# Turning a tile's own rows feature-major with DMAs in place of TensorE products, in a four-layer graph network

## The chip, the cores and the metric

The kernel runs on one core of a Trainium2 chip. The metric is the device time of one execution in microseconds (us), the median of several runs.

## The reference, cut to what matters

6250 nodes with 256 features each, and 106250 directed edges sorted by destination. Four layers, each of which takes the mean of the features of a node's neighbours, projects it with one 256x256 matrix, projects the node's own features with a second one, and adds both and a bias:

```python
def _sage_conv(x, src, dst, Wl, bl, Wr, num_nodes):
    msg = x[src]
    agg = jax.ops.segment_sum(msg, dst, num_segments=num_nodes)
    deg = jax.ops.segment_sum(jnp.ones((src.shape[0],), x.dtype), dst, num_segments=num_nodes)
    mean = agg / jnp.maximum(deg, 1.0)[:, None]
    return jnp.einsum('nd,od->no', mean, Wl) + bl + jnp.einsum('nd,od->no', x, Wr)
```

Layer 0 takes a normalised, scaled and rectified input, and its output is added to the input and normalised again. Layers 1 and 2 are rectified. Layer 3 is added to the output of layer 0 and normalised. `einsum('nd,od->no', x, Wr)` is the projection of the node's own features, which this change is about: TensorE contracts over the partitions, so the own rows (nodes on partitions) must be turned so that features lie on partitions.

## The kernel before, in words

Nodes lie in NT = 49 tiles of 128. Features are held in SBUF in two float16 parts, high and low (`hp`, [128, 2, 49, 2, 256]), for the current layer and the next; a copy of each tile goes to HBM (`h_dram[layer]`, rows of 512 float16 numbers, 1 KB).

**Two ways of summing neighbours.** The first 30 tiles (DT) are "dense": they form 15 strips of 256 destination nodes. For each strip a matrix of edge counts `a_sb` [128, 49, 256] is multiplied with all 49 source tiles, 4 matmuls of 256 columns for each (`aggregate`, L691). The counts are built in layer 0 (`count` L601, `keep` L612) and stored to HBM, 3.1 MB for a strip (`store_a` L962); layers 1 to 3 load them again, one strip ahead (`load_a` L971, when the strip before begins). The last 19 tiles (GT) are "gathered": 327 chunks (CH) of 128 edges. For each, POOL issues an indirect DMA that fetches 128 source rows of 1 KB from `h_dram` into one of 16 buffers (`msg`, RING = 16, L820), DVE makes a 0/1 matrix (L833), and PE multiplies them, 4 to 8 matmuls of some 70 columns (`add_chunk`, L679). POOL may begin a layer only when all the tiles of the layer before are stored (it waits on `h_out`).

**The order.** A layer has SLOTS = 15 x 49 = 735 slots. In slot i of strip s PE aggregates one source tile for that strip; everything else hangs on slot numbers, and every engine's instruction stream is written out in slot order. Chunk c is at the slot `chunk_slot`: from slot 92 in layer 0 and from slot 36 in layers 1 to 3, up to slot 713 in all (about one chunk in two slots). The two projections of a destination tile are a "job" (`Job`, `jobs_of`): 49 a layer, n counts them over all layers, at least 9 slots apart, but the last two of a layer 4 apart. The last two have slots 739 and 743, that is, they lie in the first slots of the next layer; the first two of layers 1 to 3 have slots 54 and 63.

**A job before the change:**
- 8 slots ahead, `turn` (L640): PE multiplies the tile's own rows, 4 blocks of 128x128 (2 parts by 2 halves of the features), with the identity, into `ps_root` (PSUM).
- 5 slots ahead, ACT copies `ps_root` to `root_t`, one of two buffers (L755).
- at the slot, `project` (L660): PE waits for `y_done` of the job before, then 6 matmuls of 256 columns for the neighbours into `ps_proj[:, 0]` and 6 for the own rows into `ps_proj[:, 1]`.
- from 4 slots behind on, DVE: two scaled sums out of PSUM (L851 and L857, the latter raises `y_done`), in layers 0 and 3 also the residual (L864) and normalisation, then the two parts of the next layer's features (L892 or L889, L897).
- 16 slots behind, SP stores the tile (`store`, L987 and L990). In layers 0 and 3 SP also loads the residual rows 6 slots ahead of the job (`load_res`, L981).

SP issues all DMAs other than the gathers, in one queue and in this order: `store_a` or `load_a`, `load_w`, `store`, `load_res`. A wait on SP holds up what is behind it.

**The start.** `Prep` normalises the input, makes the index tables and scales the weights; its late parts run in strip 1 of layer 0. SP's stream reaches the slots of that strip only when the weights of the last layers are stored (`store_weights` waits on `w_lo`, raised last in slot 31 of strip 1). POOL's gathers wait for the same. The first job is at slot 85, the first chunk at slot 92.

Of the kernel before, what the change touches and what calls it, by code (L numbers as in the profile page):

```python
# [9 lines left out]
P = 128  # L10
# [87 lines left out]
class Shared:  # L98


    def __init__(self, mem):
        self.ident = mem.sb("ident", [P, P])
        self.ident16 = mem.sb("ident16", [P, P], F16)
# [301 lines left out]
CHUNKS_FROM, CHUNKS_TO = [NT + 43] + [36] * (LAYERS - 1), SLOTS - 22  # L405
TURN_AT, ROOT_AT, Y_AT, SQRT_AT = -8, -5, 4, 10
# [14 lines left out]
def chunk_slot(layer, c):  # L421

    return CHUNKS_FROM[layer] + c * (CHUNKS_TO - CHUNKS_FROM[layer]) // CH
# [38 lines left out]
JOB_AT = {job.slot: job for job in JOBS}  # L462
FINISHED = [[job.tile for job in JOBS[layer * NT:(layer + 1) * NT]] for layer in range(LAYERS)]
# [10 lines left out]
assert len(JOB_AT) == len(JOBS)  # L474
# [19 lines left out]
def chunks_at(layer, slot):  # L494

    first = max((slot - CHUNKS_FROM[layer]) * CH // (CHUNKS_TO - CHUNKS_FROM[layer]) - 2, 0)
    return [c for c in range(first, min(first + 6, CH)) if chunk_slot(layer, c) == slot]
# [17 lines left out]
class Fast:  # L515
# [10 lines left out]
    def __init__(self, nc, mem, shared, x, out):  # L526
# [19 lines left out]
        self.root_t = sb("f_root_t", [P, 2, 2, KH, P], F16)  # L546
# [12 lines left out]
        self.ps_root = ps("f_ps_root", [P, 2, KH, P])  # L559
        self.ps_proj = ps("f_ps_proj", [P, 2, D])  # L560
# [16 lines left out]
        self.turned = sem("f_turned")  # L577
        self.root_out = sem("f_root_out")
# [53 lines left out]
    def tensor(self, pe, prep):  # L632
        nc, sh = self.nc, self.sh

        def turn(job):

            wait(pe, self.root_out, job.n)
            for k in range(KH):
                for part in range(2):
                    last = nc.tensor.matmul(self.ps_root[:, part, k, :],  # L640
                                            self.hp[:, job.layer % 2, job.tile, part, k * P:(k + 1) * P],
                                            sh.ident16[:], start=True, stop=True)
            last.then_inc(self.turned, 1)

        def project(job):
# [9 lines left out]
            for side, own in enumerate((sums, self.root_t[:, job.even])):  # L655
                if side == 1:
                    pe.wait_ge(self.root_out, job.n + 1)
                for i, (part, w_part) in enumerate(PRODUCTS):
                    for k in range(KH):
                        last = nc.tensor.matmul(self.ps_proj[:, side, :], own[:, part, k, :],  # L660
# [38 lines left out]
        def body(strip):  # L699
            layer = strip.layer  # L700
            for i in range(NT):
                slot = strip.s * NT + i
                now = layer * SLOTS + slot
                if now - TURN_AT in JOB_AT:
                    turn(JOB_AT[now - TURN_AT])
# [34 lines left out]
        for now in range(LAYERS * SLOTS, LAYERS * SLOTS + TAIL):  # L740
            if now - TURN_AT in JOB_AT:
                turn(JOB_AT[now - TURN_AT])
# [83 lines left out]
    def vector(self, dve, prep):  # L826
# [9 lines left out]
        def finish(job):  # L836
# [8 lines left out]
            def neighbours():  # L845
# [5 lines left out]
                nc.vector.scalar_tensor_tensor(out=y, in0=self.ps_proj[:, 0, :],  # L851
# [3 lines left out]
            def own():  # L855
                dve.wait_ge(self.y_part, n + 1)
                nc.vector.scalar_tensor_tensor(out=y, in0=self.ps_proj[:, 1, :],  # L857
# [99 lines left out]
    def sync(self, sp, prep):  # L957
# [73 lines left out]
class Prep:  # L1031
# [4 lines left out]
    def __init__(self, nc, mem, shared, fast, x, heads, edges, chunks, plan, starts, weights, vectors):  # L1036
# [610 lines left out]
```

## Time and profile before

| | us |
|---|---|
| median of 3 runs | 2015.1 (2012.94 to 2015.92) |
| the profiled execution | 2018.2 |
| its span, first to last instruction | 2016.4 |
| TensorE's granted clock, mean | 0.988 |
| PE / DVE / ACT / POOL busy | 1903.1 / 1044.4 / 472.1 / 1321.4 |
| DMA moved | 420.68 MB, 209 GB/s on the mean |

PE is TensorE's matmul side, PEld its weight loads (which run beside the matmuls), DVE VectorE, ACT ScalarE, POOL GpSimd, SP the engine that issues the plain DMAs. The time of an execution is a little more than its span (2018.2 and 2016.4). In the list of groups, a row has a line of the kernel, an engine, what is written from what, the shape and the count, then busy time, mean ns of one, and the engine's idle time before it with what ended it. In the timelines a row is: start, duration, engine, line, what, count, and in brackets the idle time before it.

### The profile page before, as it was taken

What the parts mean: (1) busy time and instruction counts of PE and PEld (TensorE: products, weight loads), DVE (VectorE), ACT (ScalarE), POOL (GpSimd) and SP (SyncE); (2) the same over time, 40 slices, a digit from 0 to 9 for tenths busy, and PEclk for the clock granted to TensorE, in tenths of its full rate; (3) what the DMA queues carried; (4) which work ended last, traced back from release to release, by engine and by line L of the source; (5) the groups of instructions that cost most, each with busy time, mean ns of one, the idle gap of its engine ahead of it and who ended that gap; (6) DMA issues with size and microseconds to landing.
All of it is one profiled execution on the core that took longest, in us unless ns stands there. A gap on an engine that the chain in (4) does not pass through costs nothing.

```text
span 2016.4 us, 54165 instructions
## 1 busy us (share of the span) xinstructions
PE 1903.1 (94%) x22424; PEld 1708.0 (85%) x22424; DVE 1044.4 (52%) x3838; ACT 472.1 (23%) x949; POOL 1321.4 (66%) x1358
## 2 busy tenths in 40 slices
PE   1588999999999999999999999999999999999997
PEld 0257999999999889999999889999999898999996
DVE  6867878888885233343343243343333244454444
ACT  3753545555552010010011011010011011111111
POOL 4215777777771677777772677777772777777770
PEclk9988999999999999999999999999999999999999
DMA  9636666676764566665671576676671577677671
GB/s 297 141 128 235 196 238 222 194 258 200 245 223 143 180 235 203 239 246 193 240 250 54 178 249 218 211 249 219 212 251 52 193 249 248 214 264 248 219 264 47
DMA packets 141698, 420.68 MB, mean 209 GB/s; under 512 B 28144, under 2 KB 91376, under 8 KB 134288
## 3 DMA queue, kind: packets, MB, share of 16 engines
q1 hardware_dynamic: 71664, 237.53, 31.6%
q0 software_dynamic: 69792, 179.65, 30.3%
q8 instruction: 184, 3.01, 0.6%
q14 instruction: 58, 0.48, 0.1%
HBM read 322.90 MB, written 87.75 MB: 204 GB/s over the span
## 4 chain that ended last, share of the span: by engine, by line
PE 88%; DMA 5%; DVE 3%; ACT 2%; POOL 1%; issue 1%; SPq 0%; DVEq 0%; POOLq 0%
PE f_ps_agg L691 60%; PE f_ps_proj L660 12%; PE f_ps_gather L679 9%; PE f_ps_build L601 4%; DMA f_msg<-f_h_dram,chunk_src 3%; PE f_ps_root L640 2%; DMA f_hp<-f_res 1%; DMA f_res<-f_x_dram 1%; POOL f_a L1202 1%; ACT f_a L612 1%; POOL f_msg L820 1%; ACT f_hp L1299 1%; DVE f_hot_key L624 1%; PE f_ps_gather L1251 0%; DVE f_hot_lo L627 0%
## 5 line engine op out<-in xcount | busy, mean ns | idle before, releaser
L820 POOL DMA_INDIRECT f_msg<-f_h_dram,chunk_src x1308 | 1280.2, 979 | 583.2 <-issue 283.3
L691 PE MATMUL f_ps_agg<-f_a,f_hp 128*128 128x256 f16 x11760 | 1530.5, 273 | 0.6 <-ACT f_a L612 0.6
L691 PEld LDWEIGHTS f_ps_agg<-f_a,f_hp 128*128 128x128 f16 x11760 | 1051.9, 97 | 103.0 <-ACT f_a L612 1.0
L833 DVE TENSOR_SCALAR f_hot_dst<-iota,chunk_dst 128x82 f16<-128x82 f16 (+38 forms) x1308 | 330.4, 266 | 312.4 <-PE f_ps_gather L679 306.2
L679 PE MATMUL f_ps_gather<-f_hot_dst,f_msg 128*128 128x83 f16 (+40 forms) x6432 | 396.9, 187 | 22.7 <-DMA f_msg<-f_h_dram,chunk_src 22.7
L679 PEld LDWEIGHTS f_ps_gather<-f_hot_dst,f_msg 128*128 128x128 f16 x6432 | 358.5, 97 | 48.9 <-issue 24.6
L612 ACT ACTIVATE f_a<-f_ps_build 128x392 f16<-128x392 f32 x480 | 234.8, 497 | 228.4 <-PE f_ps_build L601 217.2
L851 DVE SCALAR_TENSOR_TENSOR f_y<-f_ps_proj,f_c_sum,vec 128x256 f32<-128x256 f32 x196 | 94.4, 482 | 335.2 <-PE f_ps_proj L660 335.2
L755 ACT ACTIVATE f_root_t<-f_ps_root 128x512 f16<-128x512 f32 x196 | 116.5, 594 | 566.7 <-PE f_ps_root L640 566.7
L601 PE MATMUL f_ps_build<-f_hot_key,f_hot_lo 128*128 128x196 f16 x960 | 198.9, 263 | 21.1 <-ACT f_a L612 14.2
L624 DVE TENSOR_TENSOR f_hot_key<-iota_wide,key_t 128x392 f16<-128x392 f16 x480 | 169.7, 354 | 27.0 <-PE f_ps_build L601 25.5
L660 PE MATMUL f_ps_proj<-f_w,f_root_t 128*128 128x256 f16 x1176 | 162.0, 274 | 0.0
L768 ACT ACTIVATE f_sums_t<-f_ps_agg 128x512 f16<-128x512 f32 x60 | 35.8, 597 | 463.2 <-PE f_ps_agg L691 463.2
L627 DVE TENSOR_TENSOR f_hot_lo<-iota_wide,lo_t 128x256 f16<-128x256 f16 x480 | 136.1, 284 | 0.0
L601 PEld LDWEIGHTS f_ps_build<-f_hot_key,f_hot_lo 128*128 128x128 f16 x960 | 90.2, 100 | 50.9 <-ACT f_a L612 32.5
L660 PEld LDWEIGHTS f_ps_proj<-f_w,f_root_t 128*128 128x128 f16 x1176 | 115.9, 99 | 14.2
L660 PE MATMUL f_ps_proj<-f_w,f_sums_t 128*128 128x256 f16 x720 | 100.4, 276 | 4.4 <-DVE f_y L857 2.3
L857 DVE SCALAR_TENSOR_TENSOR f_y<-f_ps_proj,f_c_root,f_y 128x256 f32<-128x256 f32 x196 | 94.0, 480 | 2.6
L917 DVE SCALAR_TENSOR_TENSOR f_sums_t<-f_ps_agg,f_sums_t 128x512 f16<-128x512 f32 x60 | 41.4, 690 | 100.1 <-ACT f_sums_t L768 100.1
L660 PEld LDWEIGHTS f_ps_proj<-f_w,f_sums_t 128*128 128x128 f16 x720 | 70.8, 99 | 15.2 <-DVE f_y L857 2.9
L640 PE MATMUL f_ps_root<-ident,f_hp 128*128 128x128 f16 x784 | 75.7, 219 | 0.0
L759 ACT ACTIVATE f_dev_rstd<-f_mv,eps 128x1 f32<-128x1 f32 x98 | 28.6, 292 | 190.5 <-DVE f_mv L873 190.1
(120 smaller groups left out, 700.7 us busy)
## 6 DMA issues: line engine op xcount, KB each, us to landing
f_a<-f_a_dram SPq DMA_DIRECT2D x39, 3136.0 KB
f_a_dram<-f_a SPq DMA_DIRECT2D x15, 3136.0 KB, 11.6
f_msg<-f_h_dram,chunk_src POOLq DMA_INDIRECT x1308
f_h_dram<-f_hp SPq DMA_DIRECT2D x147, 128.0 KB
f_hp<-in_x_dram SPq DMA_DIRECT2D x7, 896.0 KB, 15.3
f_hp<-f_res POOLq DMA_DIRECT2D x7, 896.0 KB, 12.2
f_h_dram<-f_hp SPq DMA_DIRECT2D x7, 896.0 KB
f_res<-in_x_dram SPq DMA_DIRECT2D x49, 128.0 KB
```

The costliest lines, as they stand in the source:

```text
L601: self.nc.tensor.matmul(self.ps_build[:, g // 2 % 2, (g % 2) * KW:(g % 2 + 1) * KW], self.hot_lo[:, n // BATCH % HOTS, :, g % BATCH], self ...
L612: self.nc.scalar.activation(self.a_sb[:, strip.slot, :, 2 * GD * j:2 * GD * (j + 1)], self.ps_build[:, j % 2, 0:2 * KW].rearrange("p (d h) ...
L624: nc.vector.tensor_tensor(self.hot_key[:, slot], sh.iota_wide[:], sh.key_t[:, n:n + BATCH].unsqueeze(1).to_broadcast([P, KW, BATCH]), ALU. ...
L627: nc.vector.tensor_tensor(self.hot_lo[:, slot], sh.iota_wide[:, 0:P], sh.lo_t[:, n:n + BATCH].unsqueeze(1).to_broadcast([P, P, BATCH]), AL ...
L640: last = nc.tensor.matmul(self.ps_root[:, part, k, :], self.hp[:, job.layer % 2, job.tile, part, k * P:(k + 1) * P], sh.ident16[:], start= ...
L660: last = nc.tensor.matmul(self.ps_proj[:, side, :], own[:, part, k, :], self.w[:, job.layer % 2, w_part, side, k, :], start=(i == 0 and k ...
L679: last = nc.tensor.matmul(self.ps_gather[:, (layer * PAIRS + p) % 2, k, a:b], self.msg[:, m % RING, part * D + k * P:part * D + (k + 1) * ...
L691: last = nc.tensor.matmul(self.ps_agg[:, strip.slot, k, :], self.hp[:, strip.layer % 2, h, part, k * P:(k + 1) * P], self.a_sb[:, strip.sl ...
L755: nc.scalar.activation(self.root_t[:, job.even], self.ps_root[:], ACT.Copy).then_inc(self.root_out, 1)
L820: pool.indirect_dma_start(out=self.msg[:, m % RING, :], out_offset=None, in_=self.h_dram[layer], in_offset=bass.IndirectOffsetOnAxis(ap=sh ...
L833: nc.vector.tensor_scalar(self.hot_dst[:, m % HOT_RING, 0:CHUNK_WIDTH[c]], sh.iota[:, 0:CHUNK_WIDTH[c]], sh.chunk_dst[:, c:c + 1], None, A ...
L851: nc.vector.scalar_tensor_tensor(out=y, in0=self.ps_proj[:, 0, :], scalar=self.c_sum[:, layer, job.tile:job.tile + 1], in1=vec[:, layer, : ...
```

## The change

The own rows of a job are turned by a transposing DMA that SP issues from `h_dram` (128 rows of 512 float16 numbers) into one of three `root_t` buffers (ROOTS = 3), laid out [128 features, 4 blocks, 128 nodes]. PE's four matmuls with the identity and ACT's copy go. The DMA of job n is at the slot `turn_slot(n)`: 2 slots behind job n-3, which frees the buffer, or at slot 34 + order in a layer (NT + 28 + order in layer 0), whichever is later. SP waits in it for job n-3's projection, for the first of a layer for `h_out`, and for the very first for `total_ready` (raised in slot 27 of strip 1). The PSUM bank that is freed gives `ps_proj` a second buffer, so `project` waits for the job before the last. In layers 1 to 3 the chunks lie in slots 44 to 718, not 36 to 713; the gathered jobs move with them (49 jobs a layer as before, the last two still at 739 and 743). Some small tables of `Prep` move into `sums_t`, and the identity in float16 goes.

```diff
-CHUNKS_FROM, CHUNKS_TO = [NT + 43] + [36] * (LAYERS - 1), SLOTS - 22
-TURN_AT, ROOT_AT, Y_AT, SQRT_AT = -8, -5, 4, 10
+CHUNKS_FROM, CHUNKS_TO = [NT + 43] + [44] * (LAYERS - 1), [SLOTS - 22] + [SLOTS - 17] * (LAYERS - 1)
+TURN_FIRST, TURN_FROM, TURN_AFTER, Y_AT, SQRT_AT = NT + 28, 34, 2, 4, 10
+ROOTS = 3
...
+def turn_slot(n):
+
+    layer, order = JOBS[n].layer, JOBS[n].order
+    free = JOBS[n - ROOTS].slot + TURN_AFTER if n >= ROOTS else 0
+    return max(free, layer * SLOTS + (TURN_FROM if layer else TURN_FIRST) + order)
+
+
+TURN_AT = {turn_slot(n): JOBS[n] for n in range(len(JOBS))}
...
-        self.root_t = sb("f_root_t", [P, 2, 2, KH, P], F16)
+        self.root_t = sb("f_root_t", [P, ROOTS, 2, KH, P], F16)
...
-        self.ps_root = ps("f_ps_root", [P, 2, KH, P])
-        self.ps_proj = ps("f_ps_proj", [P, 2, D])
+        self.ps_proj = ps("f_ps_proj", [P, 2, 2, D])
...
-        def turn(job):
-
-            wait(pe, self.root_out, job.n)
-            for k in range(KH):
-                for part in range(2):
-                    last = nc.tensor.matmul(self.ps_root[:, part, k, :],
-                                            self.hp[:, job.layer % 2, job.tile, part, k * P:(k + 1) * P],
-                                            sh.ident16[:], start=True, stop=True)
-            last.then_inc(self.turned, 1)
...
-            wait(pe, self.y_done, job.n)
+            wait(pe, self.y_done, job.n - 1)
...
-                    pe.wait_ge(self.root_out, job.n + 1)
+                    pe.wait_ge(self.root_in[job.n % ROOTS], 16 * (job.n // ROOTS + 1))
...
-            if now - ROOT_AT in JOB_AT:
-                job = JOB_AT[now - ROOT_AT]
-                act.wait_ge(self.turned, job.n + 1)
-                wait(act, self.proj_done, job.n - 1)
-                nc.scalar.activation(self.root_t[:, job.even], self.ps_root[:], ACT.Copy).then_inc(self.root_out, 1)
...
+        def turn(job):
+
+            if job.n == 0:
+                sp.wait_ge(prep.total_ready, 1)
+            if job.order == 0:
+                sp.wait_ge(self.h_out, 16 * (NT // PT + NT * job.layer))
+            wait(sp, self.proj_done, job.n - ROOTS + 1)
+            sp.dma_start_transpose(self.root_t[:, job.n % ROOTS].rearrange("p c k n -> p (c k) n"),
+                                   self.h_dram[job.layer][job.tile * P:(job.tile + 1) * P, :]
+                                   ).then_inc(self.root_in[job.n % ROOTS], 16)
+
         def jobs(now):
+            if now in TURN_AT:
+                turn(TURN_AT[now])
             if now - STORE_AT in JOB_AT:
                 store(JOB_AT[now - STORE_AT])
```

## Rows read from the trace of the kernel before

**Rows 1.** The page: PE, and the 40 slices of the span.
```profile
PE 1903.1 (94%) x22424; PEld 1708.0 (85%) x22424; DVE 1044.4 (52%) x3838; ACT 472.1 (23%) x949; POOL 1321.4 (66%) x1358
...
POOL 4215777777771677777772677777772777777770
```
**Rows 2.** The page: the chain that ended last, by engine.
```profile
PE 88%; DMA 5%; DVE 3%; ACT 2%; POOL 1%; issue 1%; SPq 0%; DVEq 0%; POOLq 0%
```
**Rows 3.** The page: groups by line, gathers and turning products.
```profile
L820 POOL DMA_INDIRECT f_msg<-f_h_dram,chunk_src x1308 | 1280.2, 979 | 583.2 <-issue 283.3
...
L755 ACT ACTIVATE f_root_t<-f_ps_root 128x512 f16<-128x512 f32 x196 | 116.5, 594 | 566.7 <-PE f_ps_root L640 566.7
...
L640 PE MATMUL f_ps_root<-ident,f_hp 128*128 128x128 f16 x784 | 75.7, 219 | 0.0
```
**Rows 4.** Windows (PE, PEld, DVE, ACT, POOL busy; clock; DMA share; GB/s): layer 0, layer 2.
```profile
180.00:640.00 460.00, 459.50 (x5602) 422.07 (x5601) 375.16 (x1560) 233.46 (x499) 332.43 (x317) 0.99 0.67 222
...
1250.00:1530.00 280.00, 280.00 (x3453) 254.46 (x3452) 106.81 (x360) 28.61 (x49) 208.49 (x219) 1.00 0.64 223
```
**Rows 5.** Timeline of POOL: gathers where layers 2 and 3 begin.
```profile
1072.31 0.95 POOL L820 DMA_INDIRECT f_msg<-f_h_dram,chunk_src  x1 [0.30 <-PE f_ps_gather L679]
1112.97 0.95 POOL L820 DMA_INDIRECT f_msg<-f_h_dram,chunk_src  x1 [39.70 <-DMA f_h_dram<-f_hp]
1114.22 0.95 POOL L820 DMA_INDIRECT f_msg<-f_h_dram,chunk_src  x1 [0.30 <-issue]
...
1561.47 0.94 POOL L820 DMA_INDIRECT f_msg<-f_h_dram,chunk_src  x1 [36.52 <-DMA f_h_dram<-f_hp]
```
**Rows 6.** Timeline of PE: last chunk and last jobs of a layer, next first chunk.
```profile
1088.07 0.25 PE L679 MATMUL f_ps_gather<-f_hot_dst,f_msg 128*128 128x25 f16 x4
...
1120.72 0.24 PE L679 MATMUL f_ps_gather<-f_hot_dst,f_msg 128*128 128x1 f16 x4
...
1536.56 0.25 PE L679 MATMUL f_ps_gather<-f_hot_dst,f_msg 128*128 128x25 f16 x4
...
1541.46 0.39 PE L640 MATMUL f_ps_root<-ident,f_hp 128*128 128x128 f16 x4
1541.68 4.09 PE L691 MATMUL f_ps_agg<-f_a,f_hp 128*128 128x256 f16 x36
...
1556.11 0.82 PE L660 MATMUL f_ps_proj<-f_w,f_sums_t 128*128 128x256 f16 x6
...
1557.41 11.95 PE L691 MATMUL f_ps_agg<-f_a,f_hp 128*128 128x256 f16 x108
1569.20 0.24 PE L679 MATMUL f_ps_gather<-f_hot_dst,f_msg 128*128 128x1 f16 x4
```
**Rows 7.** Timeline of PE: two waits of layer 2 for a gather.
```profile
1136.51 0.31 PE L679 MATMUL f_ps_gather<-f_hot_dst,f_msg 128*128 128x83 f16 x4 [2.06 <-DMA f_msg<-f_h_dram,chunk_src]
...
1171.81 0.35 PE L679 MATMUL f_ps_gather<-f_hot_dst,f_msg 128*128 128x52 f16 x8 [0.92 <-DMA f_msg<-f_h_dram,chunk_src]
```
**Rows 8.** The chain in order of time (start, us): one gather of layer 2.
```profile
1160.69 10.99 DMA f_msg<-f_h_dram,chunk_src
```
**Rows 9.** Windows, columns as in rows 4: between and during a load of counts.
```profile
1208.00:1221.00 13.00, 13.00 (x186) 11.88 (x183) 2.99 (x11) 0.00 (x0) 9.95 (x11) 1.00 0.40 113
1221.00:1233.00 12.00, 12.00 (x141) 10.93 (x140) 4.74 (x15) 2.31 (x5) 8.95 (x11) 1.00 0.95 362
```
**Rows 10.** The page: the software DMA queue (packets, MB, share of 16 engines).
```profile
q0 software_dynamic: 69792, 179.65, 30.3%
```
**Rows 11.** The residual tile `f_res`: its DMAs' time from issue to landing.
```profile
DMA to landing us min/median/max: 4.7/11.0/14.7
```
**Rows 12.** Timeline of SP, where the slots of strip 1, layer 0, are reached.
```profile
165.16 0.43 SPq L962 DMA_DIRECT2D f_a_dram<-f_a  x1
165.64 3.50 SPq L981 DMA_DIRECT2D f_res<-in_x_dram  x3
```
**Rows 13.** Timeline of DVE at the same place.
```profile
180.95 0.43 DVE L864 TENSOR_TENSOR f_y<-f_y,f_res 128x256 f32<-128x256 f32 x1 [11.09 <-DMA f_res<-in_x_dram]
```
**Rows 14.** Timeline of PE at the same place.
```profile
166.20 0.82 PE L660 MATMUL f_ps_proj<-f_w,f_root_t 128*128 128x256 f16 x6
...
177.12 0.24 PE L679 MATMUL f_ps_gather<-f_hot_dst,f_msg 128*128 128x1 f16 x4 [6.48 <-DMA f_msg<-f_h_dram,chunk_src]
...
179.70 0.25 PE L679 MATMUL f_ps_gather<-f_hot_dst,f_msg 128*128 128x9 f16 x4 [1.13 <-DMA f_msg<-f_h_dram,chunk_src]
...
181.63 1.49 PE L660 MATMUL f_ps_proj<-f_w,f_sums_t 128*128 128x256 f16 x6
```

More of the change, by code:

```diff
@@ L421, in chunk_slot @@
 def chunk_slot(layer, c):
-    return CHUNKS_FROM[layer] + c * (CHUNKS_TO - CHUNKS_FROM[layer]) // CH
+    return CHUNKS_FROM[layer] + c * (CHUNKS_TO[layer] - CHUNKS_FROM[layer]) // CH
 class Job:
@@ L473 @@
 TAIL = max(JOB_AT) - LAYERS * SLOTS + 24
-assert len(JOB_AT) == len(JOBS)
+assert len(JOB_AT) == len(JOBS) == len(TURN_AT)
+assert all(slot < job.slot for slot, job in TURN_AT.items())
 assert all(JOBS[layer * NT + PAIR_JOBS[layer][p] - 1].slot - layer * SLOTS < slot
@@ L494, in chunks_at @@
 def chunks_at(layer, slot):
-    first = max((slot - CHUNKS_FROM[layer]) * CH // (CHUNKS_TO - CHUNKS_FROM[layer]) - 2, 0)
+    first = max((slot - CHUNKS_FROM[layer]) * CH // (CHUNKS_TO[layer] - CHUNKS_FROM[layer]) - 2, 0)
     return [c for c in range(first, min(first + 6, CH)) if chunk_slot(layer, c) == slot]
@@ L576, in __init__ @@
         self.w_in = sem("f_w_in")
-        self.turned = sem("f_turned")
-        self.root_out = sem("f_root_out")
+        self.root_in = [sem(f"f_root_in{b}") for b in range(ROOTS)]
         self.proj_done = sem("f_proj_done")
@@ L651, in project @@
                 pe.wait_ge(self.w_in, 16 * (job.layer - 1))
-            wait(pe, self.y_done, job.n)
+            wait(pe, self.y_done, job.n - 1)
             pe.wait_ge(self.sums_lo if job.dense else self.gather_lo, job.source + 1)
             sums = (self.sums_t if job.dense else self.sums_g)[:, :, :, job.half * P:(job.half + 1) * P]
-            for side, own in enumerate((sums, self.root_t[:, job.even])):
+            for side, own in enumerate((sums, self.root_t[:, job.n % ROOTS])):
                 if side == 1:
-                    pe.wait_ge(self.root_out, job.n + 1)
+                    pe.wait_ge(self.root_in[job.n % ROOTS], 16 * (job.n // ROOTS + 1))
                 for i, (part, w_part) in enumerate(PRODUCTS):
                     for k in range(KH):
-                        last = nc.tensor.matmul(self.ps_proj[:, side, :], own[:, part, k, :],
+                        last = nc.tensor.matmul(self.ps_proj[:, job.even, side, :], own[:, part, k, :],
                                                 self.w[:, job.layer % 2, w_part, side, k, :],
@@ L850, in neighbours @@
                 dve.wait_ge(self.proj_done, n + 1)
-                nc.vector.scalar_tensor_tensor(out=y, in0=self.ps_proj[:, 0, :],
+                nc.vector.scalar_tensor_tensor(out=y, in0=self.ps_proj[:, b, 0, :],
                                                scalar=self.c_sum[:, layer, job.tile:job.tile + 1],
@@ L856, in own @@
                 dve.wait_ge(self.y_part, n + 1)
-                nc.vector.scalar_tensor_tensor(out=y, in0=self.ps_proj[:, 1, :],
+                nc.vector.scalar_tensor_tensor(out=y, in0=self.ps_proj[:, b, 1, :],
                                                scalar=self.c_root[:, layer:layer + 1], in1=y, op0=ALU.mult,
@@ L1084, in __init__ @@
         self.low_bits, self.bits, self.lo = (columns(part, first) for part in (low_bits, bits, lo))
+        small = fast.sums_t[:].rearrange("p c k n -> p (c k n)")
+        stats, mv, dev, rstd, shift, self.start_base, self.start_f = carve(
+            small, [(2 * PT * 6, F32), (2 * PT * 2, F32), (2 * PT, F32), (2 * PT, F32), (2 * PT, F32), (WC, F32), (WC, F32)])
+        self.stats, self.mv = (part.rearrange("p (b t e) -> p b t e", b=2, t=PT) for part in (stats, mv))
+        self.dev, self.rstd, self.shift = (columns(part, 2) for part in (dev, rstd, shift))
         work = fast.hp[:, 1].rearrange("p t c d -> p (t c d)")
@@ L1098, in __init__ @@
         self.banks = [fast.ps_gather[:, b].rearrange("p k n -> p (k n)") for b in range(2)] + [
-            fast.ps_root[:].rearrange("p c k n -> p (c k n)"), fast.ps_proj[:].rearrange("p s d -> p (s d)")]
+            fast.ps_proj[:, b].rearrange("p s d -> p (s d)") for b in range(2)]
         self.count_ps = self.banks[3][:, 2 * P:2 * P + WC * (GD + 1)]
```

35 lines of the change are left out of this document (11 added, 24 removed).

## The prediction

> **What bounds the kernel now.** I read the page first. PE is busy for 94% of the span [rows 1] and holds 88% of the chain that ended last [rows 2], so the four turning matmuls of a job, 784 in all [rows 3], seem to be worth their full price. The windows agree: in the middle of layers 0 and 2 PE is busy all of the time [rows 4]. But in the slices POOL has the same 0.7 in every slice of a layer and gaps only between layers [rows 1], and in the group list a gather is 0.98 us with little idle time that anything but "issue" ends [rows 3]. So I read POOL's timeline. A gather takes 0.95 us and the next begins 0.30 us later, whatever is named as releaser [rows 5]. The last gather of layer 1 begins at 1072.31; the first of layer 2 at 1112.97, released by the stored tiles; POOL is next idle for long 36.52 us before 1561.47 [rows 5]. 327 gathers thus fill 1112.97 to 1524.95, 412.0 us, 1.26 us each: POOL never rests within a layer. PE's layer is a cycle through POOL, and for layer 2 it is cut so:
> - POOL's first gather to PE's first chunk: 1120.72 - 1112.97 = 7.75 us [rows 5, 6];
> - first to last chunk on PE: 1536.56 - 1120.72 = 415.84 us [rows 6];
> - last chunk to the end of the last job's matmuls: 1557.41 - 1536.56 = 20.85 us [rows 6];
> - from there through DVE and the store to POOL's next first gather: 1561.47 - 1557.41 = 4.06 us [rows 5, 6].
> The sum is 448.5 us. The first two together are 423.6, against POOL's 411 from its first gather to its last: PE runs only about 12.6 us behind POOL at the end of layer 2, and 1088.07 - 1072.31 = 15.8 in layer 1 [rows 5, 6]. In the 16 buffers there is room for 16 x 1.26 = 20 us. PE and POOL are almost evenly matched, and whoever relieves PE finds POOL.
>
> **What goes.** A turn holds PE for 1541.68 - 1541.46 = 0.22 us, the time until the next matmul begins (the 0.39 of the row overlaps with it) [rows 6]. 49 a layer are 10.8 us, all four layers 43. ACT's copies, 0.594 us x 196 = 116 us [rows 3], go from an engine that is half idle in layer 0 and nearly idle later [rows 4]: nothing. The second `ps_proj` buffer matters where jobs are 4 slots apart, at the very end, for about 1 us; I count nothing. The moved tables of `Prep` keep their sizes: nothing.
>
> **Layer 0** is PE's alone (459.5 of 460 us busy, POOL 332 [rows 4]), so it gives the 10.8 us. DVE, at 375 of 460, still has cover: if PE needs 449, DVE is at 0.84.
>
> **The first job loses some.** SP reaches slot 77 only after the store of the weights and of a strip of counts (3.1 MB, 165.16), and only then would issue the first turning DMA, where the load of residual rows now stands (165.64) [rows 12]. That load landed at 180.95, when DVE, which had waited 11.09 us for it, went on [rows 13]. PE needs the own rows at 166.20 [rows 14]; it would stand until about 181. Today it stands 6.48 + 1.13 = 7.6 us a little later for the first gathers [rows 14], and those would have landed meanwhile. At 181 PE would have slots 86 to 94 before it, about 6.5 us of work (3.5 before the first chunk, some 3 after), that is, be at 187.5 to 188 where it is at 181.63 now [rows 14]: +6.5 us. Ends: 0, if the DMA isn't held behind the counts, and +11. Layer 0 gives 10.8 - 6.5 = 4.3 us.
>
> **Layers 1 to 3.** A slot without a chunk takes (1569.20 - 1557.41) / 27 = 0.437 us [rows 6].
> First part: 8 slots more before the first chunk make the lead 7.75 + 3.5 = 11.25 us, at no cost by itself.
> Second part: PE's work from first to last chunk is 415.84 less about 4.5 of waits and slow matmuls after them (2.06 and 0.92 among them [rows 7]), less 46 turns (10.1), less 3 slots (1.3): 400 us. PE alone would be at its last chunk 411.2 us after POOL's first gather, at the very moment at which POOL issues it. So POOL sets that moment: 411 plus the time by which PE must be behind. What must that be? Between loads of counts the DMA engines are busy for 0.40, during one for 0.95, for 12 us [rows 9]. A gather issued at the start of such a load took 10.99 us [rows 8], and PE then waited 0.92 us for it [rows 7]. With 13 loads in a layer, each pushes PE back to about 11 us behind POOL. Between loads PE gains 11 us / 14 strips on POOL, so that at the end, one and a half strips after the last load, it is about 10 behind. The last chunk comes at 411 + 10 = 421 after the first gather; before it was 423.6 here, and some 3 more in layer 1. I take -4.5 us a layer on the mean of the three; ends -1.6 and -11 (PE only 3 us behind, were no load in the way).
> Third part: 5 slots and 3 turns less, 2.2 + 0.6 = -2.8 us. The fourth part stays.
>
> **The added DMAs.** 49 a layer of 128 KB; no row shows a transposing one. Low end: at the 362 GB/s of a loaded window [rows 9], 0.36 us of all 16 engines. High end: the 128 rows go in blocks of 128 numbers, 512 pieces of 256 bytes; a packet now takes 0.303 x 16 x 2016.4 / 69792 = 0.140 us [rows 10]; 512 / 16 x 0.14 = 4.5 us. I take 1 us, nearer to the plain transfer of the same bytes. Such a DMA adds to a load of counts when it falls into it, so PE must be about 1 us further behind: +1 us a layer (ends 0 and, below, far more). The Trainium skill speaks against the change here: its page "VectorE: DVE Perf Modes", section "The three transpose paths", has 1309 ns for a 128x128 block through the DMA crossbar and tells one to use TensorE where PSUM will do; four blocks would be an estimated 5.2 us, and by that the second rival would come true. "Advanced Engine Details and Errata", section "X-Bar Transpose (TRN2)", has 350 to 400 GB/s, by which the sum stands.
> SP's own time: a load or store holds it 0.43 us [rows 12]; even 4 us a turning DMA would leave it idle most of a job's 15 slots (9 us). Its order: behind the DMA stands a load of counts that has a strip's time, and it waits only for a job that PE has passed.
> Do they land in time? From turn to job it is at least 25 slots in mid-layer, 25 x 415.84 / 674 = 15.4 us. A load of 128 KB lands after 4.7 to 14.7 us [rows 11]: just in time behind a load of counts, late by a few us now and then. In layers 1 to 3 a late one is cheap: it pushes PE back behind POOL, as the loads of counts do anyway.
>
> **Sum.** -4.3, and three times (-4.5 - 2.8 + 1) = -6.3, -18.9: -23 us. The profiled execution's 2018.2 becomes 1995; the median lies 3.1 below it, so 1992 us.
>
> **Rivals.**
> - *PE is relieved in full (0.16).* The loads of counts hardly delay gathers, own rows are in time: layers 1 to 3 give 11 + 2.8 = 14 each, layer 0 gives 4 to 11: -46 to -53 us, 1965 to 1970. For it: PE's 94%. Against it: the waits of rows 7.
> - *DMA engines become the bound (0.27, slower).* A strip of layers 1 to 3 takes about 30 us and has 3.3 turns. With e us each, gathers and turns together hold 0.40 + 3.3e/30. A load of counts, (0.95 - 0.40) x 12 = 6.6 us of work [rows 9], then takes 6.6 / (0.95 - 0.40 - 0.11e): 15 us at e = 1, 20 at e = 2, 30 at e = 3. At e = 2 PE must be 19 us behind POOL, and 8 of the 9 us are given back; from there the 16 buffers are full, POOL stops, and each load costs its excess: at e = 2.5, 4 us x 39 loads = 156 less the gain, some 2140 us; at the high end of 4.5 more still, 2200 or over. Just past the point it is 2020 to 2060. For it: engines at 0.64 already [rows 4], and the high end. Against it: 36% are free.
> - *Late own rows eat the gain (0.12).* SP stands in waits for residual stores in layers 0 and 3 and the turning DMAs queue behind counts; layer 0, where PE isn't held by POOL, loses 5 us for each late one. With 3 to 5 of them, 2005 to 2020.
> - The change does nothing that it says: the matmuls are on a saturated PE, so this has no chance of note.
>
> **How the numbers follow.** My forecast, 1978 to 2004, has 0.45. What a measurement here can tell is about 0.2%, 4 us. Faster: 0.45 + 0.16 + half of the third = 0.67; same 0.05; slower 0.28. The range reaches from 1966 (full relief) to 2055, the near end of the saturated case; beyond lies about 0.15.
>
> **What would show it.** Right: POOL's period of 1.25 us unchanged and its span of 411 us in each layer; PE's last chunk about 10 us behind the last gather; more waits of PE for `f_msg`, though the time is shorter; PE's busy share near 90%; a stand of PE from 166 to about 181 for `root_t`; DMA share near 0.75. Wrong: gathers idle for a buffer (saturation), PE waiting for `root_t` many times in layer 0, or PE busy all of the time in layers 1 to 3.

## The result, and the profile after

The median fell from 2014.8 to 1991.3 us, a ratio of 0.9888 (95% interval 0.9873 to 0.9903). The four executions took 1988.1 to 1995.3 us. The profiled one is the longest of them, 1995.3 us, with a span of 1993.5, 22.9 less than the span before.

The page of the changed kernel: the engines, POOL and DMA engines in 40 slices, the two DMA queues (packets, MB, share of 16 engines):

```profile
PE 1861.3 (93%) x21640; PEld 1662.1 (83%) x21640; DVE 1038.5 (52%) x3838; ACT 366.8 (18%) x753; POOL 1319.5 (66%) x1357
...
POOL 4114777777773577777774677777773777777771
...
DMA  9646868779886678878984687988882788898992
...
q1 hardware_dynamic: 178288, 263.25, 41.7%
q0 software_dynamic: 69792, 179.65, 35.5%
```

PE lost its 784 turning matmuls and 42 us of busy time, and its share is 93%, where [rows 1] had 94%: its idle time rose from 113 to 132 us. POOL's busy time is unchanged. Its timeline (start, duration, what, idle time before), at the ends and starts of layers 2 and 3:

```profile
1103.67 0.94 POOL L810 DMA_INDIRECT f_msg<-f_h_dram,chunk_src  x1 [29.26 <-DMA f_h_dram<-f_hp]
...
1514.16 0.95 POOL L810 DMA_INDIRECT f_msg<-f_h_dram,chunk_src  x1 [0.30 <-issue]
...
1543.87 0.94 POOL L810 DMA_INDIRECT f_msg<-f_h_dram,chunk_src  x1 [28.76 <-DMA f_h_dram<-f_hp]
```

From the first to the last gather of layer 2 it is 1514.16 - 1103.67 = 410.5 us, as before. What shrank is POOL's rest between layers, 39.7 and 36.5 us in [rows 5]. PE's timeline at the same places:

```profile
1114.90 0.24 PE L678 MATMUL f_ps_gather<-f_hot_dst,f_msg 128*128 128x1 f16 x4
...
1521.82 0.25 PE L678 MATMUL f_ps_gather<-f_hot_dst,f_msg 128*128 128x25 f16 x4
...
1539.17 0.82 PE L659 MATMUL f_ps_proj<-f_w,f_root_t 128*128 128x256 f16 x6
1539.83 4.42 PE L690 MATMUL f_ps_agg<-f_a,f_hp 128*128 128x256 f16 x39
```

PE begins its chunks 11.2 us behind POOL's first gather (7.75 in [rows 5, 6]) and ends them 1521.82 - 1514.16 = 7.7 us behind the last (12.6); the last job's matmuls are through 18.0 us later, when the next ones begin (1539.83; 20.85 before), and 4.04 us after that POOL begins layer 3. The sum is 440.2 us, where it was 448.5.

Worked out in the same way for all layers, from POOL's first gather of a layer to that of the next (layer 3: to the end of the span); "behind" is the time from POOL's last gather to PE's last chunk:

| | layer 0 | layer 1 | layer 2 | layer 3 | behind, layers 1, 2, 3 |
|---|---|---|---|---|---|
| before | 495.9 | 451.5 | 448.5 | 454.9 | 15.8, 12.6, 15.4 |
| after | 498.2 | 440.0 | 440.2 | 449.6 | 8.2, 7.7, 13.7 |
| difference | +2.3 | -11.5 | -8.3 | -5.3 | |

Each row is one execution. Experiments 1, 4, 6, 7 and 8 below issue layer 0 just as the change does; their layer 0 took 496.5, 493.7, 497.5, 494.9 and 496.8 us, so the 498.2 is the longest of six whose mean is 496.3. Experiments 2 and 11 have the layer 0 of before, and took 496.0 and 496.1. Layer 0 is thus unchanged within some 2 us, and a difference of 4 us in it between two of the kernels with turning DMAs shows nothing.

Layer 0 begins with the wait that was forecast. First SP, then PE, at the first jobs:

```profile
164.99 0.43 SPq L952 DMA_DIRECT2D f_a_dram<-f_a  x1
165.53 11.99 SPq L991 DMA_TRANSPOSE f_root_t<-f_h_dram  x3
```

```profile
182.44 1.46 PE L659 MATMUL f_ps_proj<-f_w,f_root_t 128*128 128x256 f16 x6 [16.26 <-DMA f_root_t<-f_h_dram]
...
191.04 0.82 PE L659 MATMUL f_ps_proj<-f_w,f_sums_t 128*128 128x256 f16 x6
```

The second job's matmuls begin at 191.04, at 181.63 in [rows 14]: 9.4 us later. Over the rest of the layer the turns that PE no longer makes give back 10.6, and PE waits for DVE and ACT some 3.5 us more than before.

Part of the 9.4 is TensorE's clock. PE stood idle for 16.26 us, and from 182 to 188 us its granted clock was 0.50, the lower of its two levels, 1.2 GHz in place of 2.4 (length; PE, PEld, DVE, ACT, POOL busy; clock; DMA share; GB/s):

```profile
182.00:188.00 6.00, 5.56 (x28) 4.12 (x29) 2.33 (x7) 0.99 (x2) 3.77 (x4) 0.50 0.98 226
```

In layer 3 PE still ended 13.7 us behind POOL (15.4 before). The waits in that layer (who for whom, us in total, times, longest) show another path:

```profile
DVE f_y L854 <- DMA f_res<-f_x_dram: 81.6, 16, 8.6
```

It was 40.5 us in 13 waits before. Two of them are in the chain in order of time (start, us):

```profile
1709.86 13.73 DMA out_dram<-f_res
1723.61 5.07 DMA f_res<-f_x_dram
...
1921.44 14.49 DMA out_dram<-f_res
1935.95 5.02 DMA f_res<-f_x_dram
1940.99 0.42 DVE f_y L854
1941.63 0.27 PE f_ps_gather L678 x4
```

A finished tile's store went out at 1709.86, behind a load of counts of 1709.50, and took 13.7 us; SP stood in the wait for it before it could issue the next load of residual rows, which goes into the same one of three buffers; DVE went on only at 1728.70, late with the 0/1 matrices of the chunks, for which PE waits 3.7 us in this layer. The second case, the store of 1921.44, sets the 13.7: PE takes up again at 1941.63, a dozen us before POOL's last gather, and has no further wait up to its last chunk.

Whether this path reaches PE changes from one execution to the next. In the trace of experiment 5, whose layer 3 is issued just as here, DVE waits for residual rows as long (79.5 us, 16 times), but PE waits for DVE's 0/1 matrices only 0.5 us, ends 8.1 us behind POOL, and the layer takes 445.6 us.

### The profile page after: what moved, and what is told of

Its sections match the earlier page's. It is cut to its first block, busy times and chain, and to the rows that moved or that the text cites. A ratio compares the mean times of both kernels' runs of the same rounds, so it can differ in the third digit from the quotient of the medians.

```text
span 1993.5 us, 52405 instructions
## 1 busy us (share of the span) xinstructions
PE 1861.3 (93%) x21640; PEld 1662.1 (83%) x21640; DVE 1038.5 (52%) x3838; ACT 366.8 (18%) x753; POOL 1319.5 (66%) x1357
## 3 DMA queue, kind: packets, MB, share of 16 engines
q0 software_dynamic: 69792, 179.65, 35.5%
## 4 chain that ended last, share of the span: by engine, by line
PE 75%; DMA 15%; DVE 4%; POOL 3%; ACT 2%; issue 1%; SPq 0%; DVEq 0%
PE f_ps_agg L690 53%; PE f_ps_proj L659 10%; DMA f_msg<-f_h_dram,chunk_src 9%; PE f_ps_gather L678 8%; PE f_ps_build L610 3%; POOL f_msg L810 2%; DMA out_dram<-f_res 1%; DMA f_res<-in_x_dram 1%; DMA f_res<-f_x_dram 1%; DVE f_hot_key L633 1%; DMA f_root_t<-f_h_dram 1%; DMA f_hp<-f_res 1%; POOL f_a L1202 1%; DVE f_hot_lo L636 1%; ACT f_hp L1299 1%
## 5 line engine op out<-in xcount | busy, mean ns | idle before, releaser
L823 DVE TENSOR_SCALAR f_hot_dst<-iota,chunk_dst 128x82 f16<-128x82 f16 (+38 forms) x1308 | 323.1, 264 | 294.8 <-PE f_ps_gather L678 286.2
L678 PE MATMUL f_ps_gather<-f_hot_dst,f_msg 128*128 128x83 f16 (+40 forms) x6432 | 396.5, 187 | 22.4 <-DMA f_msg<-f_h_dram,chunk_src 18.2
L854 DVE TENSOR_TENSOR f_y<-f_y,f_res 128x256 f32<-128x256 f32 x98 | 41.7, 425 | 97.6 <-DMA f_res<-f_x_dram 81.6
L767 ACT ACTIVATE f_sums_g<-f_ps_gather 128x512 f16<-128x512 f32 x40 | 23.8, 595 | 286.6 <-PE f_ps_gather L678 264.1
```

What stands on the lines that cost most here:

```text
L678: last = nc.tensor.matmul(self.ps_gather[:, (layer * PAIRS + p) % 2, k, a:b], self.msg[:, m % RING, part * D + k * P:part * D + (k + 1) * ...
L823: nc.vector.tensor_scalar(self.hot_dst[:, m % HOT_RING, 0:CHUNK_WIDTH[c]], sh.iota[:, 0:CHUNK_WIDTH[c]], sh.chunk_dst[:, c:c + 1], None, A ...
L854: nc.vector.tensor_tensor(y, y, z, ALU.add).then_inc(self.res_done, 1)
```

## The experiments

Each is the changed kernel with one edit, unless it says otherwise. The cycles of the layers are worked out as above.

**1. The chunk steps of before.**

```diff
-CHUNKS_FROM, CHUNKS_TO = [NT + 43] + [44] * (LAYERS - 1), [SLOTS - 22] + [SLOTS - 17] * (LAYERS - 1)
+CHUNKS_FROM, CHUNKS_TO = [NT + 43] + [36] * (LAYERS - 1), [SLOTS - 22] * LAYERS
```

> The change with the chunk steps of before in layers 1 to 3 (36 to 713), the turning DMAs kept. Theory (POOL's 327 gathers pace a layer, PE must end 8 us behind POOL because of the loads of counts): 5 slots more between the last chunk and the next layer, +2.2 us a layer; PE's first chunk only 7.75 us behind POOL's first gather, so more waits at the first loads of counts, but the last chunk again about 8 us behind the last gather; 1997 to 1999 us. Rival (PE paces, the steps only shift work): 1991 us as with the change. Rival (the steps are most of the gain): 2005 us or more.

2007.9 us, ratio to the kernel before 0.9965 (0.9952 to 0.9979). The profiled execution, 2002.4 us, is near the theory: layers 1 and 2 take 443.3 and 443.6 us (+3.3), PE 8.4 and 9.3 us behind. But eleven executions lay between 1999 and 2012, and their median is 9 us above what I expected and in the range of the second rival (2005 us or more): with the turns gone, the steps are worth 16.6 us, and without the new steps the turns are worth 6.9. Where the longer executions lose it no trace shows. Their record has a lower granted clock, 0.980 to 0.982 in the four over 2010 us and 0.985 in the shortest; whether the clock or waits of PE come first stays open.

**2. The new chunk steps alone, in the kernel before.**

```diff
-CHUNKS_FROM, CHUNKS_TO = [NT + 43] + [36] * (LAYERS - 1), SLOTS - 22
+CHUNKS_FROM, CHUNKS_TO = [NT + 43] + [44] * (LAYERS - 1), [SLOTS - 22] + [SLOTS - 17] * (LAYERS - 1)
```

> The kernel before with the new chunk steps alone (44 to 718 in layers 1 to 3); PE turns the own rows as before. Theory (POOL paces): PE's work from first to last chunk is 410 us against POOL's 411, so it ends about 11.5 us behind POOL instead of 14.6 on the mean; with 2.2 us less behind the last chunk that is some -4.8 us a layer, 2000 us. Rival (the gain is PE's relief from turning): 2011 to 2015 us.

2003.7 us, 0.9942 (0.9928 to 0.9955). Layers 1 to 3 take 444.2, 445.0 and 450.4 us, PE 11.6, 12.9 and 13.8 behind. So two numbers account for some 11 us of the 23, with no work removed; the rival that gives all to PE's relief falls. Alone the steps give 11.1 us and the turns 6.9 (experiment 1), together 23.5: the two help each other.

**3. No turning DMAs from the fourth job on.** Later jobs multiply the own rows of the first three.

```diff
-            wait(sp, self.proj_done, job.n - ROOTS + 1)
+            if job.n >= ROOTS:
+                return
...
-                    pe.wait_ge(self.root_in[job.n % ROOTS], 16 * (job.n // ROOTS + 1))
+                    pe.wait_ge(self.root_in[job.n % ROOTS], 16)
```

> The change with the turning DMAs left out from the fourth job on: all later jobs use the own rows of one of the first three, so the own part of the result is wrong. PE's work is the change's. Theory (POOL paces): without these DMAs the loads of counts hold gathers up about 1 us less, 3 us in all, and layer 0 gains 1 to 3 us: 1984 to 1988 us; PE ends 6 to 8 us behind the last gather. Rival (the DMAs eat a full relief of PE): 1965 to 1970 us.

1988.4 us, 0.9868 (0.9853 to 0.9883), 2.9 us below the change; its executions, 1987.6 to 1989.5, overlap with those of the change. Layers 1 and 2 take 442.1 and 440.1 us, 2.1 more than with the DMAs and the same. Layer 0 takes 493.2 and layer 3 445.9, 5.0 and 3.7 less than in the trace of the change, but about what other traces have with all the DMAs (493.7 in experiment 4, 445.6 in experiment 5). So the DMAs cost some 3 us in all by the medians, which the spread of the executions hardly carries, and no layer can be named for it. What they do lengthen is DVE's waits for residual rows in layer 3: 45.6 us here, 40.5 before, and 76.3 to 89.3 with them (the change, experiments 1, 4 and 5). Even free of charge, the own rows don't bring the 1965 of a full relief.

**4. Two of six own-row products in layers 1 to 3.** The cross terms of the high and low parts are left out.

```diff
-                for i, (part, w_part) in enumerate(PRODUCTS):
+                products = PRODUCTS[:1] if side and job.layer else PRODUCTS
+                for i, (part, w_part) in enumerate(products):
```

> The change with 2 of the 6 own-row products of each job in layers 1 to 3 (the two cross terms of high and low parts left out, a less exact result). PE has 4 x 49 matmuls of 0.109 us less a layer, 21 us, 64 us in three. Theory (POOL paces): only what lies behind the last chunk counts, 4 jobs x 0.44 us = 1.7 us a layer, so about 1986 us, and PE's busy time falls by 64 us while its waits for gathers rise by as much. Rival (PE paces): 1927 us.

1987.0 us, 0.9861 (0.9839 to 0.9883). PE's busy time and its waits for gathers (in total, times, longest), each from its view:

```profile
PE 1815.9 (92%) x21052; PEld 1612.3 (81%) x21052; DVE 1038.5 (52%) x3838; ACT 365.8 (18%) x753; POOL 1318.0 (66%) x1357
```

```profile
PE f_ps_gather L679 <- DMA f_msg<-f_h_dram,chunk_src: 55.0, 40, 2.6
```

Some 64 us of matmuls less, 588 of them, bring 4 us; the waits rise from 18.2 to 55.0. POOL's first to last gather stays at 411.2, 411.4 and 410.7 us. This is the plainest evidence that PE no longer sets layers 1 to 3. (PE's busy time falls by 45 us only. The own-row matmuls take 63 us less, but the unchanged aggregation takes 12 us more, at a lower granted clock: 0.98, 0.98 and 0.97 in layers 1 to 3, where the change has 1.00, 1.00 and 0.99.)

**5. The first three turning DMAs early.**

```diff
         store_a(Strip(0, 0))
+        for n in range(ROOTS):
+            turn(JOBS[n])
         prep.store_weights(sp)
...
-            if now in TURN_AT:
+            if now in TURN_AT and TURN_AT[now].n >= ROOTS:
```

> The change with the turning DMAs of the first three jobs issued ahead of the store of the weights and of the strip of counts, behind nothing but total_ready (some 161 us). Theory: PE's stand of 16 us before the first own product goes, its waits of 6 to 8 us for the first gathers come back: 8 to 9 us less, 1982 to 1984 us. Rival (layer 0 is held by something else afterwards, DVE or the stores of counts): 1989 to 1992 us.

1984.4 us, 0.9853 (0.9835 to 0.9871). SP issues them at 160.88, and PE takes the first own rows without a wait; the waits for the first gathers are back:

```profile
166.11 0.82 PE L659 MATMUL f_ps_proj<-f_w,f_root_t 128*128 128x256 f16 x6
...
176.55 0.25 PE L678 MATMUL f_ps_gather<-f_hot_dst,f_msg 128*128 128x1 f16 x4 [6.22 <-DMA f_msg<-f_h_dram,chunk_src]
```

Layer 0 takes 488.5 us, 9.7 less than in the trace of the change and 7.8 less than the mean of the six.

**6 and 7. Each turning DMA of layers 1 to 3 twice, and three times.** The extra ones go to `hot_key`, idle by then. Shown for k - 1 extra ones:

```diff
+            if job.layer:
+                for i in range(k - 1):
+                    m = (job.n - NT) * (k - 1) + i
+                    wait(sp, self.again[m % 4], 16 * (m // 4))
+                    room = self.hot_key[:].rearrange("p a b c -> p (a b c)")[:, 512 * (m % 4):512 * (m % 4 + 1)]
+                    sp.dma_start_transpose(room.rearrange("p (c n) -> p c n", n=P),
+                                           self.h_dram[job.layer][job.tile * P:(job.tile + 1) * P, :]
+                                           ).then_inc(self.again[m % 4], 16)
```

> The change with each turning DMA of layers 1 to 3 issued twice, the second into buffers that nobody reads. Theory: at 1 us of the 16 engines each, a load of counts lasts 3 to 5 us longer, PE must end 11 to 13 us behind POOL instead of 8: +3 to +5 us a layer, 2000 to 2006 us. Rival (DMA time is free until the engines are full): 1991 us. Rival (engines saturate already): over 2040 us.

> Each turning DMA of layers 1 to 3 issued three times. Theory: by the working of the saturation case, with 3 us of the 16 engines per job a load of counts lasts 20 us or more, the 16 gather buffers run out and POOL stops: DMA share over 0.95, POOL idle before gathers for a buffer or with gathers longer than 0.95 us, 2100 us or more. Rival (contention grows linearly): 2010 to 2016 us.

Twice: 2022.2 us, 1.0026 (1.0005 to 1.0046). Three times: 2042.6 us, 1.0153 (1.0098 to 1.0208). Both theories missed, and in the same way. Layers 1 and 2 take 439.8 and 439.8 us with two (no cost at all), 444.2 and 443.2 with three; layer 3 takes 478.0 and 490.3. Of these three layers only layer 3 has residual rows to load, and its waits, with two, are:

```profile
DVE f_y L855 <- DMA f_res<-f_x_dram: 127.4, 22, 15.0
```

```profile
PE f_ps_gather L679 <- DVE f_hot_dst L824: 23.0, 9, 8.3
```

81.6 us of the first became 127.4, and PE's waits for DVE rose from 3.7 us to 23.0. The gather buffers never ran out in layers 1 and 2, though the mean DMA share of these layers was 0.90 and 0.91 with two and 1.02 and 1.03 with three, as the profile sums it: POOL kept its pace, and PE ended 11.6 and 11.0 us behind it with three.

So the added DMAs cost time in layer 3, where the loads of residual rows come late. Two things on SP can make them late, and the two runs do not separate them. One is the issue of the added DMAs, each of which holds SP (ns, min/median/max, with two, then with three):

```profile
L1000 SPq DMA_TRANSPOSE f_hot_key<-f_h_dram x147: 1188/1334/8008, 664.9 to 2001.2; - x147
```

```profile
L1000 SPq DMA_TRANSPOSE f_hot_key<-f_h_dram x294: 1189/1304/10299, 660.5 to 2018.2; - x147
```

Issuing DMAs takes 121 us of SP's time in layer 3 after the change, 242 with two and 322 with three. The other is the landing of a store before the next load may be issued (15.94 us from 1715.78 on, with two, then 8.63 us for the load). But SP's own waits for such landings do not grow: 40.0 us after the change, 33.9 with two, 16.6 with three. With three, the issues of the added DMAs are 14.2% of the chain that ended last in layer 3, the landings of results 8.8%.

**8. Small loads of counts.** Only the first of 49 source tiles' counts are brought in layers 1 to 3; the others are stale.

```diff
-            sp.dma_start(self.a_sb[:, strip.slot].rearrange(strip_bytes),
-                         self.a_dram[LAYER_STRIPS[strip.layer][strip.s]]
+            sp.dma_start(self.a_sb[:, strip.slot, 0:1].rearrange(strip_bytes),
+                         self.a_dram[LAYER_STRIPS[strip.layer][strip.s]][:, 0:SW]
```

> The change with loads of counts in layers 1 to 3 that bring only the first of 49 source tiles (64 KB in place of 3.1 MB); the rest is stale, so the neighbour sums of dense tiles are wrong. Theory: it is these loads that set how far PE must be behind POOL. PE's last chunk then comes 2 to 3 us behind the last gather in place of 8: -5 us a layer, 1975 to 1978 us, and DMA share falls below 0.6. Rival (the distance has another cause): 1990 us.

1978.4 us, 0.9815 (0.9799 to 0.9832). Layers 1 to 3 take 437.5, 437.0 and 441.0 us, PE 4.2, 4.4 and 4.4 behind POOL's last gather; for layer 2:

```profile
1510.22 0.95 POOL L810 DMA_INDIRECT f_msg<-f_h_dram,chunk_src  x1 [0.30 <-issue]
```

```profile
1514.63 0.25 PE L678 MATMUL f_ps_gather<-f_hot_dst,f_msg 128*128 128x25 f16 x4
```

It is the loads of counts that account for 3.3 to 4 of the 7.7 to 8.2 us; the other 4.2 to 4.4, where I had expected 2 to 3, have another cause, which was not looked for. The waits of layer 3 for residual rows are gone too.

**9. The same bytes in pieces**, on top of experiment 5: seven pieces of 448 KB, 6 slots apart.

```diff
-        def load_a(strip):
-            wait(sp, self.agg_done, strip.q - 1)
-            sp.dma_start(self.a_sb[:, strip.slot].rearrange(strip_bytes),
-                         self.a_dram[LAYER_STRIPS[strip.layer][strip.s]]
+        def load_a(strip, piece):
+            if piece == 0:
+                wait(sp, self.agg_done, strip.q - 1)
+            else:
+                now = (strip.s - 1) * NT + 6 * piece
+                wait(sp, self.chunk_done,
+                     strip.layer * CH + sum(chunk_slot(strip.layer, c) < now for c in range(CH)))
+            at = slice(PT * piece, PT * (piece + 1))
+            sp.dma_start(self.a_sb[:, strip.slot, at].rearrange(strip_bytes),
+                         self.a_dram[LAYER_STRIPS[strip.layer][strip.s]][:, at.start * SW:at.stop * SW]
```

> The kernel of e7 with each load of counts of layers 1 to 3 cut into seven pieces of 448 KB, 6 slots apart, each paced by PE's chunk counter. The same bytes move. Theory (it is the burst of 3.1 MB that holds gathers and residual loads up): PE's last chunk comes 4 to 5 us behind the last gather in place of 8, as with the small loads of e9, and layer 3 loses its waits for residual rows: 1984 less 3 x 3.5 = 1972 to 1975 us. Rival (it is the amount of data, not the burst): 1984 us.

1974.3 us, 0.9796 (0.9783 to 0.9809). Layers 1 to 3: 437.6, 437.4, 441.9 us; 5.4, 5.2 and 5.1 behind. The waits for residual rows in layer 3 fell from 79.5 us in experiment 5 to 0.4. PE was 8.6, 7.4 and 8.1 us behind there, and with hardly any bytes 4.2 to 4.4 (experiment 8). So it is mostly the burst, not the amount.

**10. Later chunk steps on top of that**, 50 to 726.

```diff
-CHUNKS_FROM, CHUNKS_TO = [NT + 43] + [44] * (LAYERS - 1), [SLOTS - 22] + [SLOTS - 17] * (LAYERS - 1)
+CHUNKS_FROM, CHUNKS_TO = [NT + 43] + [50] * (LAYERS - 1), [SLOTS - 22] + [SLOTS - 9] * (LAYERS - 1)
```

> e10 with chunk steps 50 to 726 in layers 1 to 3 in place of 44 to 718. Theory: POOL's 410 us stay, the last chunk is at slot 723 in place of 715, 8 slots less behind it, 3.5 us a layer, as long as PE, which then starts its chunks 2.6 us later, isn't the last (its own work gives a cycle of about 433 us, POOL's 410 + 4.5 + 14.5 + 4 = 433): 6 to 10 us less than e10, 1963 to 1968 us. Rival (PE sets the cycle as soon as the lag is gone): as e10.

1960.9 us, 0.9737 (0.9724 to 0.9751), the best of the study and 2 us below the expected range. The cycles are 433.5, 434.4 and 438.1 us, 3.0 to 4.1 less each, with PE 5.9, 7.2 and 7.5 us behind POOL. Another 2.5 us of the trace are in layer 0, which the edit does not touch.

**11. The kernel before with the pieces and the steps of experiment 10**, PE turning its own rows.

> The kernel before (PE and ACT turn the own rows) with the two other things of e11: chunk steps 50 to 726 in layers 1 to 3 and loads of counts in pieces. It tells what the turning DMAs are worth once PE's own work sets the cycle. Theory: PE has 0.22 x 49 = 10.8 us more a layer than in e11, whose cycles of 433.5 to 434.4 us are already PE's own work, and ends 16 us or more behind POOL's last gather; layers 1 to 3 take 442 to 445 us, layer 0 some 7 more than in e7 (495.9 and 488.5): 1994 to 2000 us. Rival (POOL paces all the same): 1961 to 1970 us.

1993.4 us, 0.9886 (0.9870 to 0.9903): 440.2, 443.1 and 448.1 us. The window from 1140 to 1520 (length; PE, PEld, DVE, ACT, POOL busy; clock; DMA share; GB/s), layer 2, has PE without a gap, and PE has no waits in layers 1 and 2:

```profile
1140.00:1520.00 380.00, 380.00 (x4668) 345.54 (x4666) 145.43 (x489) 37.82 (x66) 282.43 (x297) 1.00 0.72 221
```

Here PE sets the cycle, 13.1, 15.6 and 16.8 us behind POOL at the end, and here the turning DMAs are worth most of the 10.8 us a layer that they take off PE: against experiment 10, 6.7, 8.7 and 10.0 us in layers 1 to 3, 8.0 in layer 0. Without them this kernel reaches just the time of the change.

**12. Plain DMAs of the same 128 KB.** The own rows arrive unturned.

```diff
-            sp.dma_start_transpose(self.root_t[:, job.n % ROOTS].rearrange("p c k n -> p (c k) n"),
-                                   self.h_dram[job.layer][job.tile * P:(job.tile + 1) * P, :]
+            sp.dma_start(self.root_t[:, job.n % ROOTS].rearrange("p c k n -> p (c k n)"),
+                         self.h_dram[job.layer][job.tile * P:(job.tile + 1) * P, :]
```

> The change with plain DMAs of the same 128 KB in place of the transposing ones; the own rows arrive unturned, so the own part of the result is wrong. Theory (the transposing form costs packets, 544 of them and 1 us of the 16 engines, where a plain one has about 128 and 0.4 us): packets of the hardware queue fall from 178288 to about 97000, its share from 41.7% to 35 or 36%, SP is held 0.4 us in place of 1.2, and layer 3 loses its waits; layers 1 and 2 stay at 440 us. Rival (the form costs nothing): share and time as with the change.

One execution, 1983.6 us, so its time says little; layers 0 to 3 take 491.5, 440.9, 440.0 and 443.9 us. DVE still waits 58.2 us for residual rows in layer 3, waits that I had expected to go. The DMA queues, and then SP's issue (ns, min/median/max):

```profile
q1 hardware_dynamic: 99888, 263.24, 36.2%
q0 software_dynamic: 69792, 179.65, 30.2%
```

```profile
L991 SPq DMA_DIRECT2D f_root_t<-f_h_dram x196: 319/320/1297, 165.7 to 1960.3; - x196
```

In the changed kernel:

```profile
L991 SPq DMA_TRANSPOSE f_root_t<-f_h_dram x196: 1189/1200/4863, 165.5 to 1972.0; - x196
```

## Why the prediction held, and where it did not

The forecast was 1992 us, the median is 1991.3. It rests on one reading, that POOL's gathers fill a layer and PE is only just slower; on it the largest number of the profile, PE's 94%, was set aside. That reading held. That the sum came within 1 us is luck, as several of its terms missed by more and cancelled. Step by step:

- **POOL's pace.** Forecast 411 us from first to last gather, measured 408.6 to 411.7 in layers 1 to 3 of all kernels but the two with added DMAs in layer 3. Experiment 4, in which PE has 21 us less to do a layer and POOL's span stays, shows that it is what holds.
- **The lead at the start**, forecast 11.25, measured 11.23. It came to 8.0 in layer 1, where the first chunk was early already before (4.9 us).
- **How far behind PE must end**, forecast 10 us plus 1 for the new DMAs. Measured 8.2 and 7.7 in layers 1 and 2. The cause was right in part: the loads of counts make about half of it (experiments 8 and 9). The size was 3 us too large; why a load late in the layer pushes PE back less than the 11 us of [rows 8] was not tried. In layer 3 it was 13.7, by a path that my sum for these layers didn't have: I had named SP's waits for residual stores only as a rival, and there for the own rows, which were in time. The loads of residual rows weren't; in the trace of experiment 5 they were as late, and PE was only 8.1 behind.
- **Behind the last chunk**, forecast -2.8, measured 18.01 - 20.85 = -2.84.
- **The first job**, forecast a stand until 181 us and +6.5 in all; PE went on at 182.44, and the second job was 9.4 late. I had put the turning DMA at the landing of the load that it displaces, without its own time, and had 6.5 us for the matmuls after it, which took 191.04 - 182.44 = 8.6: the first six needed 1.46 us, at a granted clock of 0.50, in place of the 0.82 of the first row of [rows 14]. The price stood in [rows 14]: after a stand of 6.48 us the six at 181.63 took 1.49.
- **Layer 0**, forecast -4.3, measured +2.3, and +0.4 on the mean of the six traces that issue it alike. Besides the first job, 3.5 us of the relief turned into waits of PE for DVE and ACT, for which I had left nothing. This term was mis-sized most.
- **The price of a turning DMA**, taken as 1 us of the 16 engines between 0.36 and 4.5. Measured: 0.417 x 1993.5 - 0.316 x 2016.4 = 194 us for 196, 0.99 us each, with what they add to the other packets of their queue; the plain form by the same sum 0.41 (experiment 12). The 512 pieces were nearly right (106624 packets more, 544 each), the 0.14 us for each was far too much (0.99 x 16 / 544 = 0.03). The Trainium skill's 1309 ns for a 128x128 block ("VectorE: DVE Perf Modes", "The three transpose paths") would be an estimated 5.2 us for four, which the prediction took as time of the 16 engines; the trace says 0.99. Its "TRN2 transpose DMAs are as fast as regular DMAs" ("Advanced Engine Details and Errata", "X-Bar Transpose (TRN2)") doesn't hold here by a factor of 2.4, and 131072 bytes in 0.99 us are 132 GB/s where that section expects 350 to 400.
- **What it costs**, +1 us a layer in layers 1 to 3: this step failed as to the place. In layers 1 and 2 it costs nothing, even twice over. By the medians of experiment 3 all the DMAs together cost 2.9 us, near the 3 of the sum; in which layer, one trace of each cannot tell. Twice and three times over, it is layer 3 that pays, by 28 and 41 us.
- **The signs.** Right: POOL's span and period, the stand of PE, the DMA share of 0.78. PE's waits for gathers rose from 15.1 to 18.2 us in layers 1 to 3, not by much; over the whole span they fell from 22.7, as layer 0 lost its own. PE's share near 90% was a slip: 43 us off the 1903 and 23 off the span make 93%, as measured.

So the total is closer than its parts: in the two traces layers 1 and 2 gave 3.6 us a layer more than forecast on the mean, layer 3 gave 1.0 less and layer 0 gave 6.6 less. The two rivals with a time far off were ruled out, the full relief by experiments 3 and 4, saturation at 2 us per job by experiment 6. Its point lies above 3 us per job for the gathers of layers 1 and 2 (experiment 7), where the rival's working had 30 us for a load of counts and PE was 11 to 12 us behind; what gave way in layer 3 at 2 was the loads of residual rows.

## What to carry to other kernels

An engine that is 66% busy can set the pace, if its idle time is made of equal small gaps within a stage and one long one between stages: read its timeline, not its share. When two engines are that close, ask how far behind the slower one must run; here about half of that distance came from bursts of 3.1 MB, and cutting the same bytes into pieces was worth 10 us where removing 784 matmuls alone was worth 7. Work that is moved to a queue of DMAs can pay there in order and issue time, where a late load holds up another engine, before the DMA engines are the bound. And a layer's time from one trace has to be held against other traces of the same instructions before a cost is read from it.

## What the runs showed of the hardware

- A transposing DMA of 128 x 512 float16 numbers makes 544 packets and takes 0.99 us of the 16 DMA engines, a plain one 0.41; SP is held 1.20 us by its issue (median; up to 4.86), by the plain one 0.32. The second ones added 0.486 x 2021.6 - 0.417 x 1993.5 = 151 us for 147, the third ones 0.533 x 2037.2 - 0.486 x 2021.6 = 103 us for 147.
- They slow the others' packets: the gathers' 69792 packets take 0.355 x 1993.5 = 708 us of the 16 engines beside them, 0.302 x 1981.9 = 599 us beside plain ones, and 0.303 x 2016.4 = 611 us before the change.
- A gather of 128 rows by POOL has a fixed period of 1.25 us (0.95 and 0.30), at a mean share of the DMA engines of 0.65 in the middle of layer 2 (1140 to 1520 us) before as of 0.83 after the change, and of 1.02 in layer 1 of experiment 7.
- After PE stood for 16.26 us its granted clock was at the level of 1.2 GHz (0.50 from 182 to 188 us), and six matmuls took 1.46 us in place of 0.82. In experiment 4, where PE waits 55.0 us for gathers in waits of up to 2.6 us, the mean clock was 0.977 against 0.987.
